# Attention with routed experts on one core: routing inside the output projection, five tiles turned ahead, a shorter plan, no GpSimd subtractions, planes read early

**Profiler page.** How to read it: one execution, slowest core, us unless ns; L and a number is a source line. 1 busy time by engine, 2 the same in 40 slices (tenths; PEclk the granted TensorE clock), 3 DMA queues, 4 the chain that set the end, 5 groups by cost and what they waited for, 6 DMA issues and landing times. The chain is left out here.

```text
span 1364.2 us, 16329 instructions
## 1 busy us (share of the span) xinstructions
PE 1288.2 (94%) x6080; PEld 1050.8 (77%) x6080; DVE 927.8 (68%) x1542; ACT 701.9 (51%) x883; POOL 204.1 (15%) x146
## 2 busy tenths in 40 slices
PE   7999999999999999999999999999999999994793
PEld 5889877777997777779977777898777776873672
DVE  6227778774777787657787785676877867767344
ACT  4334456657435656673366656635566586213230
POOL 4130001001200001012000010210010002524121
PEclk9999999999999999999999999999999999996897
DMA  6730003024310022045000200411010048543766
GB/s 218 236 111 20 12 1 99 5 83 145 113 52 12 12 88 64 24 145 165 1 12 19 74 24 13 122 49 58 1 36 1 24 124 256 192 171 125 232 194 221
DMA packets 72622, 121.23 MB, mean 89 GB/s; under 512 B 10431, under 2 KB 32959, under 8 KB 72544
## 3 DMA queue, kind: packets, MB, share of 16 engines
q1 hardware_dynamic: 59696, 82.29, 19.2%
q0 software_dynamic: 9008, 30.56, 6.6%
q10 hardware_dynamic: 3840, 7.34, 1.6%
HBM read 92.57 MB, written 48.49 MB: 103 GB/s over the span
## 5 line engine op out<-in xcount | busy, mean ns | idle before, releaser
L783 DVE TENSOR_TENSOR work<-banks,work 128x1024 fp32r<-128x1024 f32 (+3 forms) x248 | 294.0, 1185 | 152.4 <-ACT banks L717 150.1
L716 ACT ACTIVATE work<-banks 128x1024 fp32r<-128x1024 f32 (+3 forms) x248 | 247.2, 997 | 275.7 <-PE banks L904 275.7
L763 DVE TENSOR_REDUCE a_m_part<-banks 128x1 f32<-128x384 f32 (+1 forms) x640 | 329.2, 538 | 69.9 <-PE banks L878 59.7
L912 PE MATMUL banks<-work,values_hi 128*97 128x512 f32 (+1 forms) x960 | 302.0, 396 | 0.0
L717 ACT ACTIVATE banks<-banks 128x1024 f32<-128x1024 f32 (+3 forms) x248 | 246.0, 992 | 0.0
L878 PE MATMUL banks<-a_kt_hi,a_q_hi 96*128 96x384 f32 (+1 forms) x640 | 202.2, 344 | 4.2 <-DVE a_m_part L763 4.0
L902 PE MATMUL banks<-a_q_hi,a_kt_hi 97*128 97x512 f32 (+1 forms) x480 | 190.5, 397 | 2.5 <-DVE work L783 2.5
L903 PE MATMUL banks<-a_q_lo,a_kt_hi 96*128 96x512 f32 (+1 forms) x480 | 190.2, 396 | 0.0
L904 PE MATMUL banks<-a_q_hi,a_kt_lo 96*128 96x512 f32 (+1 forms) x480 | 189.0, 394 | 0.0
L912 PE MATMUL banks<-work,values_lo 128*97 128x512 f32 (+1 forms) x480 | 189.0, 394 | 0.0
L912 PEld LDWEIGHTS banks<-work,values_hi 128*97 128x97 f32 (+1 forms) x960 | 154.5, 163 | 39.9 <-ACT group_result L726 2.2
(11 more groups left out here) (183 smaller groups left out, 1521.1 us busy)
## 6 DMA issues: line engine op xcount, KB each, us to landing
slot_rows<-empty_slots SPq DMA_DIRECT2D x8, 2112.0 KB, 12.9
landing<-context_t POOLq DMA_DIRECT2D x14, 768.0 KB, 7.9
queries_t<-queries_leaving SPq DMA_DIRECT2D x24, 256.0 KB, 2.9
queries_landing<-queries_t POOLq DMA_DIRECT2D x16, 384.0 KB, 3.9
sums_spread<-softmax_sums SPq DMA_DIRECT2D x16, 384.0 KB, 3.1
attended_t<-group_result SPq DMA_DIRECT2D x16, 384.0 KB, 3.4
values_lo<-attended_t SPq DMA_DIRECT2D x8, 768.0 KB, 5.8
e_xg<-slot_rows SPq DMA_DIRECT2D x23, 264.0 KB, 4.2
```

Source lines behind the costliest of these rows:

```text
L716: nc.scalar.activation(p_at(0, g)[0:m, cols], s_in[:, cols], ACT.Exp, scale=SCALE)
L763: nc.vector.reduce_max(m_part[:, j, c:c + 1], m_ps[:, n % 2, 0:CHUNKS[c][1]], AX_X).then_inc(mm_reduced, 1)
L783: nc.vector.tensor_tensor(p_at(1, g)[0:m, cols], full[:, cols], p_at(0, g)[0:m, cols], ALU.subtract).then_inc(p_split if whole else p_half ...
L912: last = nc.tensor.matmul(o_ps[0:R, half, :], stationary, moving, start=(t == 0 and n == 0), stop=(t == NTL - 1 and n == 2))
```

**Old kernel.**

| what | us |
|---|---|
| time, median of 3 | 1363.7 |
| profiled execution: its own time / its span | 1365.98 / 1364.2 |
| TensorE busy, VectorE busy, ScalarE busy, GpSimd busy | 1288.2, 927.8, 701.9, 204.1 |
| Wo matmuls of the eight tiles | from 1137.5 to 1221.1 |
| first matmul of expert tile 0 | 1236.4 |
| first matmul of expert tile 4 | 1268.7 |
| end of the last expert matmul | 1340.7 |
| first and last add of the planes | 1349.8, to 1361.0 |
| TensorE busy and granted clock, 1220 to 1240 | 13.9 of 20, 0.66 |
| TensorE busy and granted clock, 1240 to 1260 | 4.0 of 20, 0.65 |
| TensorE busy and granted clock, 1280 to 1300 | 13.6 of 20, 0.83 |

**Reference program.**

```python
def layernorm(x, eps=1e-05):
    m = mean(x, axis=-1); v = var(x, axis=-1)
    return (x - m) / sqrt(v + eps)

def xattn(latents, context, Wq, Wk, Wv, Wo):      # B=4, Q=256, D=512, CTX=1601, H=16, KV=4, HD=96
    hidden = concatenate([context, latents], axis=1)
    q = (latents @ Wq.T)   # 16 heads of 96
    k = (hidden @ Wk.T)    # 4 heads of 96, each serves 4 query heads
    v = (hidden @ Wv.T)
    attn = softmax(q . k / sqrt(HD))
    return (attn . v) @ Wo.T

def ffn(x, W_gate, b_gate, W_e, b_e):             # 8 experts, 512 -> 512, 2 of them for each token
    logits = x @ W_gate + b_gate
    _, top_idx = top_k(logits, 2)
    y_all = relu(einsum('bsd,edh->bseh', x, W_e) + b_e)
    return take_along_axis(y_all, top_idx[..., None], axis=2).mean(axis=2)

x = x + xattn(layernorm(x), ctx_4096, Wq, Wk, Wv, Wo)
x = x + ffn(layernorm(x), W_gate, b_gate, W_e, b_e)
```

**Change tried.**

- The subtractions that GpSimd did (the remainders of the attended tiles, `split_o`, and of the weights of experts 6 and 7, `split_later`) go to VectorE; GpSimd does two one-column operations a tile instead (`find_ids`, before on VectorE).
- The turn and the gate product of tile i-1 run inside the Wo matmuls of tile i (at the seventh and tenth of twelve row blocks), where before the turn ran after tile i and the gate product inside tile i+1. The counting product moves from the eighth to the third block.
- Five expert tiles are turned before the first expert matmul (before: four), from five row buffers; six PSUM banks take the tiles' results (before: four); the buffers of `r` go from four to three.
- The plan is computed by a sum of jumps per expert, in 13 steps, and now stands ahead of the splits of the weights of experts 4 to 7 in VectorE's order.
- x1 is read back in eight pieces of 256 KB, one with each of eight row loads, where before one transfer of 2 MB did it.
- The two planes of `chosen_rows` are read one after the other, each as soon as the tiles that write to it are placed (`plan_finish`), on SyncE's queue; before, both were read after the last tile, on two queues. The adds take two token tiles at once.

```diff
+        RING, XG, XT, RR, YB = 3, 3, 5, 3, 6
...
-        ey_at = [banks[:, n, :] for n in (2, 3, 0, 1)]
+        ey_at = [banks[:, n, :] for n in (2, 3, 4, 5, 0, 1)]
...
+        BIAS_LAG, X1_FROM = 4, 12
+        PLANNED = 13
+        FINISHED = PLANNED + 6
         CREDIT = 2 * (FIRST - 1)
         ANY_ORDER = EARLY_TILES + 3
+        FIRST_HALVES = [[4, 5], [6], [7]] + [[]] * (NT - 3)
...
+        def rows_at(j):
+            if j < XG:
+                return xg_ring[:, j, :], xg_loaded[j], 16
+            if j < EARLY_TILES:
+                return xg_early[:, j - XG, :], xg_loaded[XG], 16 * (EARLY_TILES - XG)
+            n = j - EARLY_TILES
+            return xg_ring[:, n % XG, :], xg_loaded[n % XG], 16 * (n // XG + 2)
+        def rows_before(j):
+            return j - EARLY_TILES if j < EARLY_TILES + XG else j - XG
...
-            def split_o(n):
-                pool.wait_ge(o_hi_done, n - AHEAD + 1)
-                nc.gpsimd.tensor_tensor(o_lo[n % SLOTS], o_lo[n % SLOTS].bitcast(F32), o_hi[n % SLOTS],
-                                        ALU.subtract).then_inc(o_split, 1)
...
-            def split_later(e):
-                for h in range(2):
-                    pool.wait_ge(later_hi_done, 2 * (e - FIRST) + h + 1)
-                    nc.gpsimd.tensor_tensor(split_of(1, e, h), later_raw[2 * (e - FIRST) + h], split_of(0, e, h),
-                                            ALU.subtract).then_inc(later_split, 1)
+            def find_ids(j):
+                at, loaded, count = rows_at(j)
+                pool.wait_ge(loaded, count)
+                nc.gpsimd.tensor_scalar(second[:, j:j + 1], at[:, D + 1:D + 2], limit[:, j:j + 1], float(T), ALU.is_lt, ALU.mult
+                                        ).then_inc(ids_step, 1)
+                pool.wait_ge(ids_step, 2 * j + 1)
+                nc.gpsimd.tensor_scalar(ids[:, j:j + 1], second[:, j:j + 1], at[:, D:D + 1], None, ALU.add).then_inc(ids_step, 1)
             def place_r(j):
                 pool.wait_ge(r_done, j + 1)
                 pool.wait_ge(ids_step, 2 * (j + 1))
-                pool.indirect_dma_start(chosen_dram, bass.IndirectOffsetOnAxis(ap=ids[:, j:j + 1], axis=0), r[:, j % 4, :], None,
-                                        bounds_check=TOP_K * T - 1, oob_is_err=False).then_inc(r_placed[j % 4], 16)
+                pool.indirect_dma_start(chosen_dram, bass.IndirectOffsetOnAxis(ap=ids[:, j:j + 1], axis=0), r[:, j % RR, :], None,
+                                        bounds_check=TOP_K * T - 1, oob_is_err=False).then_inc(r_placed[j % RR], 16)
             nc.gpsimd.memset(xs[:, :, D:ROW], 0.0).then_inc(pads_set, 1)
-            split_o(2)
             pool.wait_ge(l_spread, 16)
             nc.gpsimd.tensor_tensor(o_sb[0:HD, :], o_sb[0:HD, :], l_bc[:], ALU.mult).then_inc(o_normed, 1)
-            split_o(3)
-            split_o(4)
             pool.wait_ge(emptied, EMPTIED)
-            place_rows(0)
-            split_o(5)
-            place_rows(1)
-            split_o(6)
-            place_rows(2)
-            split_o(7)
-            for n in range(3, NT):
+            for n in range(NT):
                 place_rows(n)
-            split_later(6)
-            split_later(7)
+            pool.wait_ge(early_planned, 1)
+            for j in range(EARLY_TILES):
+                find_ids(j)
+            pool.wait_ge(planned, 1)
             for j in range(TILES):
                 place_r(j)
+                if j + EARLY_TILES < TILES:
+                    find_ids(j + EARLY_TILES)
...
+                if n == NT - 1:
+                    for j in range(XG, EARLY_TILES):
+                        load_rows(j)
...
             sp.wait_ge(att_done, NT)
-            load_b(0)
-            for j in range(XG, TILES):
-                if j == EARLY_TILES:
-                    sp.wait_ge(planned, 1)
-                    for s in range(RING):
-                        sp.wait_ge(rows_placed[s], 32 * len(range(s, NT, RING)))
-                sp.wait_ge(xt_turned, j - XG + 1)
-                sp.wait_ge(ids_step, 2 * (j - XG + 1))
+            for j in range(3):
+                load_b(j)
+            sp.wait_ge(planned, 1)
+            for s in range(RING):
+                sp.wait_ge(rows_placed[s], 32 * len(range(s, NT, RING)))
+            for j in range(EARLY_TILES, TILES):
+                sp.wait_ge(xt_turned, rows_before(j) + 1)
+                sp.wait_ge(ids_step, 2 * (rows_before(j) + 1))
                 load_rows(j)
-                if j >= XG + 2:
-                    sp.wait_ge(z_done, j - XG - 1)
-                load_b(j - XG + 1)
-                if j == 2 * EARLY_TILES:
-                    for s in range(2):
-                        sp.wait_ge(x1_stored[s], 16 * NT // 2)
-                    sp.wait_ge(later_split, CREDIT + 2 * (E - FIRST))
-                    sp.dma_start(x1_all[:], x1_dram.rearrange("(t p) h -> p t h", p=P)).then_inc(x1_loaded, 16)
-            for j in range(TILES - 2, TILES):
+                if j >= BIAS_LAG + 3:
+                    sp.wait_ge(z_done, j - BIAS_LAG - 2)
+                    load_b(j - BIAS_LAG)
+                t = j - X1_FROM
+                if 0 <= t < NT:
+                    if t == 0:
+                        for s in range(2):
+                            sp.wait_ge(x1_stored[s], 16 * NT // 2)
+                        sp.wait_ge(later_split, CREDIT + 2 * (E - FIRST))
+                    sp.dma_start(x1_all[:, t, :], x1_v[t]).then_inc(x1_loaded, 16)
+            sp.wait_ge(plan_step, FINISHED)
+            placed = [[sp.value_load(placed_plan[0:1, k, s:s + 1], min_val=32, max_val=16 * len(range(s, TILES, RR)))
+                       for s in range(RR)] for k in range(TOP_K)]
+            for j in range(TILES - BIAS_LAG, TILES):
                 sp.wait_ge(z_done, j - 2)
                 load_b(j)
-            sp.wait_ge(y_done, TILES)
-            for s in range(4):
-                sp.wait_ge(r_placed[s], 16 * len(range(s, TILES, 4)))
-            for t in range(0, NT, 2):
-                sp.dma_start(chosen_rows[:, t, :, :], chosen_v[t]).then_inc(chosen_loaded[t], 16)
-            for t in range(0, NT, 2):
-                sp.wait_ge(sum_step, 2 * (t + 1))
-                sp.dma_start(out_v[t], x1_all[:, t, :]).then_inc(out_stored[0], 16)
+            for k in range(TOP_K):
+                for s in range(RR):
+                    sp.wait_ge(r_placed[s], placed[k][s])
+                for q in range(PAIRS):
+                    tiles = slice(2 * q, 2 * q + 2)
+                    sp.dma_start(chosen_rows[:, k, tiles, :], chosen_v[k][:, tiles, :]).then_inc(chosen_loaded[k][q], 16)
...
+                if e == FIRST + 1:
+                    act.wait_ge(xt_turned, EARLY_TILES)
+                    act.wait_ge(ids_step, 2 * EARLY_TILES)
+                if e == FIRST + 2:
+                    for s in range(2):
+                        act.wait_ge(x1_stored[s], 16 * NT // 2)
...
-                if i >= 1:
-                    copy_x2(i - 1)
...
-                if i < FIRST:
-                    round_first(FIRST + i)
-                if i + 3 < NT:
-                    round_o(i + 3)
+                for k in FIRST_HALVES[i]:
+                    round_first(k)
                 if i == 1:
                     act.wait_ge(o_stored, 16)
                     load_later(act, 5)
                 if i == FIRST:
                     act.wait_ge(first_split, 2 * FIRST)
                     load_later(act, 6)
+                copy_x2(i)
+                if i + 3 < NT:
+                    round_o(i + 3)
...
-            copy_x2(NT - 1)
-            for j in range(XT):
+            for j in range(3):
                 round_x(j)
-            for s in range(2):
-                act.wait_ge(x1_stored[s], 16 * NT // 2)
-            for e in range(FIRST, E):
+            round_later(FIRST)
+            for j in range(3, XT):
+                round_x(j)
+            for e in range(FIRST + 1, E):
                 round_later(e)
             for j in range(TILES):
-                act.wait_ge(z_done, j + 1)
-                if j >= 4:
-                    act.wait_ge(r_placed[j % 4], 16 * (j // 4))
-                nc.scalar.activation(r[:, j % 4, :], z[:, j % 2, :], ACT.Relu, scale=1.0 / TOP_K).then_inc(r_done, 1)
                 if j + XT < TILES:
                     round_x(j + XT)
-            act.wait_ge(y_done, TILES)
-            for s in range(4):
-                act.wait_ge(r_placed[s], 16 * len(range(s, TILES, 4)))
-            for t in range(1, NT, 2):
-                act.dma_start(chosen_rows[:, t, :, :], chosen_v[t]).then_inc(chosen_loaded[t], 16)
-            for t in range(1, NT, 2):
-                act.wait_ge(sum_step, 2 * (t + 1))
-                act.dma_start(out_v[t], x1_all[:, t, :]).then_inc(out_stored[1], 16)
+                act.wait_ge(z_done, j + 1)
+                if j >= RR:
+                    act.wait_ge(r_placed[j % RR], 16 * (j // RR))
```

(160 more changed lines are left out.)

119 lines of the change are left out of this document (43 added, 76 removed).

**Effect.** Change in run time: -1.3%.

| | before | after |
|---|---|---|
| median, us | 1362.73 (4 runs, 1361.11 to 1364.78) | 1346.28 (4 runs, 1342.87 to 1348.06) |
| profiled execution: its own time / span | 1365.98 / 1364.2 | 1345.51 / 1343.7 |

The ratio is 0.9871, with a 95% interval of 0.9851 to 0.9892: 16.4 us faster by the medians.

A forecast was written before the change was run, and what follows sets the result against it. The prediction took TensorE as the resource in the last 220 us, with four waits around it setting the end. Its terms, 4 - 11 - 8 + 3 - 8.5 = -20.5, gave 1343 us, 1333 to 1353 in 8 cases of 10.

The forecast's parts named there:

- The plan: From the Wo stage to the fifth tile: short plan ready earlier, TensorE's wait for rows falls to about 3 us; -11.
- the two waits that it named: After the Wo stage: TensorE's 16.3 us wait for rows falls to about 3; row 8's load costs 5 us anew.
- x1 in pieces: Expert tile loop: eight pieces end the 6.4 us TensorE wait behind the 2 MB read and the slow clock after; -8.
- a tight ring: Expert tile loop: scatter, ids, next load over GpSimd tight at 9.5 us for three tiles, pieces compete with it; +3.
- The planes: After the last tile: the 11.7 us reads run under the empty tiles, adds can begin at once; -8.5 us.
- The Wo stage: Wo stage: 18 matmuls now run behind the wait for first rows, 3.2 us lost, plus a routing product, 0.8; +4.

**Why the prediction was right, and where its terms were off.**

The forecast was 1343 us (1333 to 1353), 20.5 us less than the time of before that it had; the change measured 16.4 us less, 1346.28 us, which lies inside the range. The main cause is that three waits at the end of the kernel were cut, of comparable size: for the rows of the sixth expert tile, for the rows behind the big read of x1, and for the read of the two planes. Against them stands a longer Wo stage. In the profiled pair (20.5 us apart) this reads -8.4, -10.9, -4.2 and +2.8 us.

- **The plan (forecast -11 from the Wo stage to the fifth tile, measured -8.4).** The mechanism was right. The late plan held the rows of the sixth tile, TensorE waited 16.3 us, and now waits 1.7. With the short plan alone put back behind the weight splits, the wait was 18.2 us and the kernel took 1354.67 us, 8.4 more. So without its early place the short plan (3.1 us, where it had taken 13.4) won nothing; what a long plan would cost in the early place was not run. The forecast also had the cost of it: the splits, now in front of the first tile's bias addition, hold the scatter and the next loads. It put this at 5 us; two waits of 4.3 and 2.0 measured 6.4. Together the two waits that it named come out as forecast: 13.3 less and 5 more there, 14.6 less and 6.35 more measured, 8.3 us both times. The other 2.7 of its 11 us, for which it names no source, did not come: from the Wo stage to the first expert matmul the gain was 1.3 us, and the stretch from there to the fifth tile, its waits taken off, got 1.3 us longer. The wait of 2.8 us for the rows of the fourth tile is not new; in the kernel before it was 2.5, in TensorE's timeline:

```profile
1235.65 1.12 PE L1728 MATMUL banks<-identity_sb,e_xg 128*128 128x128 f32 x4 [2.46 <-DMA e_xg<-slot_rows]
```

- **x1 in pieces (forecast -8, and +3 for a tight ring: -5 together, measured -10.9).** With one 2 MB read put back alone, a row load took 11.6 us, TensorE waited 7.4 us, the tile loop was 8.8 us longer in the profile and the kernel took 1352.27 us, 6.0 more; so the mechanism holds, at 6 to 9 us where 8 were forecast. The pieces alone in the kernel before brought 3.5 us, since smaller waits (5.0 us in five) stayed in its loop; something else in the changed loop took these too, which of its changes is not shown. The +3 for the ring of scatter, ids and next load over GpSimd was mis-sized for the profiled execution, where after 1265 one wait for rows of 0.6 us is left. But the same loop took 61.4, 61.7 and 60.8 us in three profiles and 65.8 and 65.4 in two others, with waits of up to 2 us for rows: so the slack is thin, as forecast, and a part of the cost showed in two of the five profiles. What decides it was not tested.
- **The planes (forecast -8.5, measured -4.2).** This step failed in size. It took it that the read would be hidden under several empty tiles, so that the adds could start at once. Tiles 0 to 21 all had to be placed before the second plane was read, and only one tile ran behind them: the scatter of tile 21 landed at 1327.7, 2.6 us after the bias addition of the very last tile, and the second plane's first piece at 1331.7. Seven of eight adds (8.6 us) stood behind that. That scatter itself took 3.9 us to land, while the first plane was being read; the last scatter of the kernel before, with no such read beside it, took 2.1. With the planes read only after the last tile the tail was 26.2 us long (19.3 in the changed kernel, 23.5 before) and the kernel took 1354.34 us. With the adds in the order of the planes the tail was 17.5 us; that kernel took 1343.35 us, not clearly less than 1346.28.
- **The Wo stage (forecast +4, measured +2.8 in the profiled pair).** The mechanism was right. TensorE asks for the first token tile's rows in the middle of the second Wo tile, at 1150; they were ready at 1155.1 (forecast 1155.5). With this one turn moved back behind the second Wo tile the wait fell from 4.8 to 1.3 us, the Wo stage from 86.2 to 83.5 us, and the kernel took 1341.95 us, less by the medians, though the intervals overlap. The six turns that follow inside the Wo tiles cost no wait. The size is less sure than the sign: this stage's old code took 83.4 us in one profile and 80.2 in another, the new one 86.0 to 88.7 in five profiled kernels.

That the sum hit the difference of the profiled pair to the tenth is luck: the loop gained 5.9 us more than forecast and the Wo stage lost 1.2 less, the tail gained 4.3 less, the plan 2.6 less.

**What to carry to other kernels.**

Where an engine computes addresses or a plan for later loads, its place in that engine's program can count as much as its length: a plan of 3.1 us behind eight splits (15 us) cost as much as one of 13.4 us behind four. A step moved inside a stage to overlap it must be checked for its first pass, whose input may be late for another reason; move all passes but that one. And before you count a read as hidden under the last tiles, count which tiles it really has to wait for.

**What the runs showed of the hardware.**

VectorE and GpSimd held each other up, and for whole instructions. In the kernel before, four VectorE operations of the plan, which ran beside GpSimd's subtractions, took 2.25, 2.40, 2.00 and 1.86 us; the first has 8 columns, and its like takes 0.17 us. These four make 8.5 of the 13.4 us of the old plan. At the pace of their like (0.17 to 0.35 us each) they would take about 1 us, so by this estimate some 7.5 of the 10.3 us that the new plan saves came from the subtractions that left GpSimd, and the rest from its fewer steps. GpSimd's and VectorE's timelines of before:

```profile
1244.25 4.63 POOL L1249 TENSOR_TENSOR e_w<-e_keys_raw,e_w 128x1024 fp32r<-128x1024 f32 x2 [7.15 <-ACT e_w L1377]
```

```profile
1244.36 2.25 DVE L1602 TENSOR_TENSOR e_ends<-e_ends,e_early_ends 128x8 f32<-128x8 f32 x1
```

After the change it went the other way. A one-column GpSimd operation took 2.36 us instead of 0.30 when VectorE's two splits (2.35 us, from 1239.62) began just ahead of it, and this held up ScalarE's next rounding, which waits for these ids, until 1243.74:

```profile
1239.30 0.31 POOL L1275 TENSOR_SCALAR e_second<-e_xg,e_limit 128x1 f32<-128x1 f32 x1
1239.70 2.36 POOL L1278 TENSOR_SCALAR e_ids<-e_second,e_xg 128x1 int32<-128x1 f32 x1
```

ScalarE's timeline:

```profile
1243.74 2.01 ACT L1418 ACTIVATE e_w<-e_tail_raw 128x1024 fp32r<-128x1024 f32 x2 [4.76 <-POOL e_ids L1278]
```

The Trainium skill, "SBUF — State Buffer", section "SBUF: two separate sides", says that the port pair which the two share is locked for a whole instruction, by a VectorE operation with two SBUF inputs against a GpSimd one that reads SBUF, and that the one that comes second waits. Both traces agree with it: the blocked operation ended within 0.3 us of a blocking one each time, in the changed kernel with the second of the two splits in a row. So small GpSimd operations are not free beside large two-input ones of VectorE.

A wait of TensorE costs more than its length. Behind the wait of 7.38 us in the kernel with x1 read in one piece, the first pair of expert matmuls took 1.20 us where pairs take 0.63 at full clock. Around the changed kernel's wait of 4.84 us at 1150 the granted clock was 0.83, in the window from 1140 to 1160; from 1155 to 1160, right behind the wait, it was 0.51, about the lower of its two levels (1.2 and 2.4 GHz), and from 1160 to 1165 it was 1.00 (columns: window, length, then the engines' busy time, the granted clock, DMA share, GB/s):

```profile
1140.00:1160.00 20.00, 15.16 (x60) 12.03 (x58) 14.77 (x17) 11.20 (x13) 2.34 (x1) 0.83 0.78 225
```
